# A decoder layer on one core: the Gram product in four 512-column matmuls over two slots, and the last product of the cross stage in two parts of two chunks

## Chip, cores and metric

The kernel runs on one core of one Trainium2 chip. The metric is the device time of one execution in microseconds; shown are the median of three runs and one profiled execution.

## What is computed

One decoder layer with normalisation behind each part, over 16 sequences of 64 rows of 512 values (1,024 rows in all, float32):

```python
x = layernorm(x + self_attention(x))          # 32 heads, 8 key heads, 4 bit weights
x = layernorm(x + cross(x, ctx))
x = layernorm(x + ffn(x))                     # ternary weights, hidden 2048
```

The change lies in the cross part, which is a linear attention with 8 heads of 64. Here it is with b sequences in pairs, 8 pairs of 2 x 64 tokens:

```python
qh = softmax(Wq @ q, over the 64 values of a head) * SCALE
kh = softmax(Wk @ k, over the 512 columns n)
context = einsum('bhdn,bhen->bhde', kh, Wv @ v)
out = Wo @ einsum('bhde,bhdn->bhen', context, qh) + bo
out = out / max(norm of out over its 64 rows, 1e-12) * g * sqrt(64)
```

With q the rows of x seen as 64 x 512 matrices and k = v = ctx, the kernel never forms Wv @ v. It takes the Gram product of ctx with exp of the key logits (gm), multiplies it by a folded matrix u of Wv and Wo (nb), scales rows by the key sums into m_sb, and multiplies m_sb with the query weights (ob).

## The kernel before, in words

Three stages follow each other: attention (to about 570 us of the profile), cross (`cross_block`, about 585 to 849 us) and feed-forward (from about 849 us). The change touches `cross_block` alone.

The cross stage handles 8 tiles of 128 rows, a tile being two sequences (batches b = 0 and 1). A tile has 8 slots, four per batch; slot n has s = n modulo 8, b = s // 4, t = s modulo 4. `schedule` (L951) calls `slot` for n = 0 to 64 + LATE - 1 on every engine, so each engine has a fixed order of instructions written out by hand, and engines meet through semaphores alone. `live(n, lag, ALL)` is true when the step that stands `lag` slots behind has work. `tile_at(n, steady, last)` (L943) gives the tile whose step is due in slot n: in the steady state `steady` counts slots from that tile's own first slot (a number of 8 or more is a later tile's slot), and the last tile uses `last` slots after slot 64 instead, since nothing else is left there.

In slot n the engines do this, in this order:

- TensorE (PE): ql, the query logits of step n, 2 matmuls of 512 columns in float16 (L1026), which waits until VectorE has shifted the ones before (`q_shifted`), as ql has one buffer; kl, the key logits of step n + 1, 2 matmuls (L1003), two buffers; the Gram part of step n - 2 (L1058), 4 matmuls of 128 columns in float32, each recorded as two, the two halves in column halves of the array; 4 transposes of e_k of step n - 1 into trk (L1068); 4 transposes of p_q of step n - 3 into trp (L1075), which waits for the copy of trp of the step before; if t = 2, the m product of g_t and u into nb (L1087); one chunk of ob, 2 matmuls of 512 columns (L1014), in slots 3 to 6; the norm product (L1100) in slot 0, where the tile's squares are summed into nb; and the spread product (L1108) in slot 3, which writes the inverse norm over all columns of nb.
- VectorE (DVE): k_neg, the maximum of kl (L1148); q_rcp (L1152); k_bias (L1156); q_max (L1160); p_q, the shifted logits (L1163); q_sum of the step before (L1172); if t = 2, r_k and two instructions for m_sb (L1184), which wait for the m product; then ss in slot 0, y (L1200) in slot 4, the norm statistics (L1205) in slot 6 and their end (L1210, L1212) in slot 7.
- ScalarE (ACT): the p_t copy of trp (L1244); the exponential e_k (L1252); if t = 1, the copy g_t of gm (L1258); the e_t copy of trk (L1264); the exponential of p_q (L1269); the split of the other batch's rows into two float16 parts (L1231, L1234) in slots 0 and 5; two bias passes o_sb and sq over ob (L1278, L1279) in slot 7; a scaling of the next rows (L1224) in slot 4.
- GpSimd (POOL): p_q times q_rcp (L1313); its part of the splits in slots 1 and 5 (L1301, L1305); the inverse root and its widening (L1322, L1325) in slot 1; z (L1332) in slot 5; rstd (L1337) in slot 7; the normalised rows (L1342) in slot 0.
- SyncE (SP): loads of the context columns c_t, once `g_done` says that their buffer is free (L966), then x and ctx rows of the next tile (L960, L962), and x_res (L970), in one queue.

The tuples at L877 to L880 hold these places as (steady, last). Behind slot 64 the last tile's four ob chunks all stand in one slot, the feed-forward scales are worked out in slots 64, 66 and 68 on VectorE (`ffn_scales`, L1120) with two small PE steps in slots 65 and 67 (L1033, L1036), and VectorE quantises four chunks of feed-forward weights in slots 68 to 71 (L854, L862).

Of the kernel before, what the change touches and what calls it, by code (L numbers as in the profile page):

```python
# [52 lines left out]
def live(n, lag, steps):  # L53

    return not isinstance(n, int) or 0 <= n - lag < steps
# [811 lines left out]
def cross_block(nc, ins, keep, x1_dram):  # L867
# [8 lines left out]
    NQ = SLOTS - 2  # L876
    LATE = 13  # L877
    ATTEND, SQUARE, NORM, SPREAD, REST, ADD, STATS, SCALE, LAST = ((3, 3), (7, 4), (8, 5), (11, 7), (12, 8), (13, 9),
                                                                   (14, 10), (15, 11), (16, 12))
    ROOT = (9, 6)  # L880
    with ExitStack() as ctx:
# [115 lines left out]
        def _(pe):  # L997
# [21 lines left out]
            def slot(i, s, n):  # L1019
# [18 lines left out]
                if isinstance(n, int) and n == 1:  # L1038
# [6 lines left out]
                    last.then_inc(m["folded"], 1)  # L1045
                if live(n, 2, ALL):
                    bk, tk = ((s - 2) % SLOTS) // NT, (s - 2) % NT
                    pe.wait_ge(m["kt_copied"], n - 1)
                    if s == 2:
                        pe.wait_ge(m["ct_in"][0], 16 * i + 16)  # L1050
                    elif s == 6:
                        pe.wait_ge(m["ct_in"][1], 16 * i + 16)
                    if tk == 0:
                        reached(pe, m["g_copied"], seq)
                    for r in range(NT // 2):
                        for half in range(2):
                            j = half * (NT // 2) + r
                            last = nc.tensor.matmul(gm[half * XD:(half + 1) * XD, tk * P:(tk + 1) * P],  # L1058
                                                    c_t[:, bk, j * XD:(j + 1) * XD],
                                                    e_t[:, bk, j, tk * P:(tk + 1) * P],  # L1060
                                                    start=(r == 0), stop=(r == NT // 2 - 1))
                    if tk == NT - 1:
                        last.then_inc(m["g_done"], 1)
# [7 lines left out]
                if live(n, 3, ALL):  # L1071
# [5 lines left out]
                    last.then_inc(m["q_turned"], 1)  # L1077
                if t == 2 and live(n, NT, ALL):
                    if isinstance(n, int) and n == NT + 2:
                        pe.wait_ge(m["u_done"], 1)  # L1080
                    pe.wait_ge(m["g_copied"], seq)
                    if s == 2:
                        reached(pe, m["ss_copied"], i - 1)
                    else:
                        reached(pe, m["attended"], i - 1)
                    for c in range(NT):
                        last = nc.tensor.matmul(nb[:, c * P:(c + 1) * P], g_t[:, c * P:(c + 1) * P],  # L1087
                                                u[:, c * P:(c + 1) * P], start=True, stop=True)
                    last.then_inc(m["m_done"], 1)
                for c in range(NT):  # L1090
                    j = tile_at(n, ATTEND[0] + c, ATTEND[1])
                    if j is not None:
                        attend(j, c)
# [22 lines left out]
        def _(dve):  # L1116
# [26 lines left out]
            def slot(i, s, n):  # L1143
# [25 lines left out]
                if live(n, 1, ALL):  # L1169
# [3 lines left out]
                                            AX.X, ALU.add).then_inc(m["q_summed"], 1)  # L1173
                if t == 2 and live(n, NT, ALL):
                    seq = 2 * i + b
                    reached(dve, m["m_scaled"], seq - 1)
                    nc.vector.reciprocal(r_k[:], z_k[:, 1 - b, :]).then_inc(m["r_k_done"], 1)
                    dve.wait_ge(m["m_done"], seq)
                    dve.wait_ge(m["r_k_done"], seq)
                    j = (seq - 1) // 2  # L1180
                    reached(dve, m["o_done"], j - 1)
                    for h in range(2):
                        rows = slice(h * XD, (h + 1) * XD)
                        last = nc.vector.tensor_tensor(  # L1184
                            m_sb[rows, j % 2, 1 - b, :, :],
                            nb[rows, :].rearrange("p (c o) -> p c o", c=NT)[:, :, h * XD:(h + 1) * XD],
                            r_k[rows, :, None].to_broadcast([XD, NT, XD]), ALU.mult)
                    last.then_inc(m["m_scaled"], 1)
# [31 lines left out]
        def _(act):  # L1220
# [15 lines left out]
            def slot(i, s, n):  # L1236
# [10 lines left out]
                if live(n, 0, ALL):  # L1247
                    act.wait_ge(m["k_biased"], n + 1)
                    reached(act, m["k_turned"], n - 1)
                    if t == 0:  # L1250
                        reached(act, m["r_k_done"], 2 * i + b - 1)
                    nc.scalar.activation(e_k[:, s % 2, :], kl[:, n % 2, :], ACT.Exp, bias=k_bias[:], scale=k_scale,  # L1252
                                         accum_out=z_k[:, b, t:t + 1]).then_inc(m["k_exped"], 1)
                if t == 1 and live(n, NT, ALL):
                    seq = 2 * i + b
                    act.wait_ge(m["g_done"], seq)
                    reached(act, m["m_done"], seq - 1)
                    nc.scalar.activation(g_t[:], gm[:], ACT.Copy).then_inc(m["g_copied"], 1)  # L1258
                if live(n, 1, ALL):
# [7 lines left out]
                if live(n, 0, ALL):  # L1267
                    act.wait_ge(m["q_shifted"], n + 1)
                    nc.scalar.activation(p_q[:, n % NQ, :], p_q[:, n % NQ, :], ACT.Exp,  # L1269
                                         scale=wq_scale).then_inc(m["q_exped"], 1)  # L1270
                if s == 0 and live(n, 0, ALL):
                    split(i, 1)
# [370 lines left out]
```

## Time and profile before

| what | value |
|---|---|
| median of 3 runs | 1028.14 us (1026.6 to 1030.48) |
| profiled execution, its own time | 1029.62 us |
| its span | 1027.7 us |
| PE busy, share of the span | 930.8 us, 91% |
| DVE, ACT, POOL busy | 772.6, 627.4, 508.9 us |
| mean granted TensorE clock | 0.972 |

The span runs from the first to the last instruction, and all starts are counted from the span's start. A timeline row gives the start, the busy time, the engine, the line of the kernel, the operation with output and inputs, the number of instructions merged, and in brackets how long the engine sat idle before it and what released it. Busy times of neighbours overlap, so the distance between two starts says what an instruction costs its engine in a row of others. PEclk is the granted TensorE clock as a share of 2.4 GHz, and 0.50 is 1.2 GHz.

### The profile page before, as it was taken

The page shows a single profiled execution, that of the slowest core. Times are in us where ns is not written, and L with a number is a line of the kernel's source. Part 1 is how long each engine was busy: PE and PEld are TensorE (multiplying, and loading weights), DVE is VectorE, ACT ScalarE, POOL GpSimd, SP SyncE. Part 2 cuts the span into 40 slices and gives each one's busy share as a digit, 9 for nine tenths or more (in the row PEclk, how much of TensorE's full clock was granted, in tenths as well). Part 3 has the DMA queues.
Part 4 walks back from the last instruction along what each step waited for, and adds up shares of the span by engine and source line. Part 5 has one row for each costly group of instructions (what it writes and reads, how often), then busy time and mean ns, then how long its engine had stood idle before and what let it go on. Part 6 is the DMA issues. An engine that isn't in the chain of part 4 may idle for free. (4 is left out here: it accounts for less than half of the span.)

```text
span 1027.7 us, 24340 instructions
## 1 busy us (share of the span) xinstructions
PE 930.8 (91%) x9038; PEld 613.0 (60%) x9038; DVE 772.6 (75%) x1495; ACT 627.4 (61%) x1598; POOL 508.9 (50%) x420
## 2 busy tenths in 40 slices
PE   0559999999999999999999599999999949999997
PEld 0557767767777777777776155555555534444443
DVE  6679989999668777867676288888888846866544
ACT  2367878878666666666666278888888714343200
POOL 1458878878622233222322144557765569964000
PEclk9889999999999999999999789999999978999999
DMA  8745555453212232213101131111100004431011
GB/s 323 242 146 168 159 196 156 162 156 84 66 43 83 86 119 86 91 31 119 43 12 33 42 108 42 33 42 38 41 32 28 16 10 127 140 93 52 1 41 41
DMA packets 46803, 90.74 MB, mean 88 GB/s; under 512 B 6048, under 2 KB 12064, under 8 KB 46688
## 3 DMA queue, kind: packets, MB, share of 16 engines
q1 hardware_dynamic: 45008, 87.76, 26.9%
q8 instruction: 73, 1.20, 0.5%
q10 hardware_dynamic: 1680, 1.44, 0.4%
q14 instruction: 42, 0.34, 0.1%
HBM read 84.82 MB, written 4.36 MB: 87 GB/s over the span
## 5 line engine op out<-in xcount | busy, mean ns | idle before, releaser
L462 PE MATMUL pj<-keep_xt_hi,keep_weights 128*128 128x128 f16 x2560 | 234.2, 222 | 27.5 <-PEq L68 11.8
L462 PEld LDWEIGHTS pj<-keep_xt_hi,keep_weights 128*128 128x128 f16 x2560 | 197.8, 99 | 48.2 <-issue 41.7
L462 PE MATMUL pj<-keep_xt_lo,keep_weights 128*128 128x128 f16 x1280 | 225.8, 222 | 0.0
L815 POOL TENSOR_TENSOR rot<-by_cos,by_sin 128x640 f32<-128x640 f32 x64 | 108.4, 1694 | 234.7 <-DVE by_sin L569 234.7
L532 PE MATMUL oacc<-keep_weights,c_hi 128*128 128x512 f16 x512 | 153.4, 381 | 2.5 <-DVE c_lo L678 2.5
L742 ACT ACTIVATE by_sin<-pj 64x256 f32<-64x256 f32 (+1 forms) x256 | 110.6, 432 | 40.2 <-PE pj L462 35.2
L462 PEld LDWEIGHTS pj<-keep_xt_lo,keep_weights 128*128 128x128 f16 x1280 | 127.1, 99 | 0.0
L767 ACT ACTIVATE probs<-probs,neg_max 128x64 f32<-128x64 f32 x256 | 85.9, 336 | 28.4 <-DVE neg_max L658 23.8
L1313 POOL TENSOR_TENSOR p_q<-p_q,q_rcp 128x512 f32<-128x512 f32 x64 | 66.8, 1043 | 67.1 <-DVE q_rcp L1152 63.2
L532 PE MATMUL oacc<-keep_weights,c_lo 128*128 128x512 f16 x256 | 97.5, 381 | 0.0
L854 POOL TENSOR_SCALAR keep_below<-keep_raw,keep_thr 128x512 bf16<-128x512 f32 x44 | 78.6, 1797 | 25.9 <-DVE keep_ternary L862 25.2
L532 PEld LDWEIGHTS oacc<-keep_weights,c_hi 128*128 128x128 f16 x512 | 46.0, 98 | 49.1 <-DVE c_lo L678 3.1
L678 DVE TENSOR_TENSOR c_lo<-pv,c_hi 128x512 f16<-128x512 f32 x64 | 43.7, 683 | 40.2 <-ACT c_hi L776 39.9
L567 DVE TENSOR_TENSOR by_cos<-pj,keep_cos 128x256 f32<-128x256 f32 (+1 forms) x128 | 61.8, 483 | 13.2 <-ACT by_sin L742 13.2
L569 DVE TENSOR_TENSOR by_sin<-by_sin,keep_sin 128x256 f32<-128x256 f32 (+1 forms) x128 | 69.3, 541 | 0.0
L1252 ACT ACTIVATE e_k<-kl,k_bias,keep_xfac 128x512 f32<-128x512 f32 x64 | 49.9, 780 | 30.6 <-DVE k_bias L1156 30.4
L688 DVE TENSOR_TENSOR qk_lo<-rot,qk_hi 128x640 f16<-128x640 f32 x64 | 63.7, 995 | 1.5 <-ACT qk_hi L784 1.4
L1514 ACT ACTIVATE h_hi<-h 128x512 f16<-128x512 f32 x32 | 20.2, 630 | 65.0 <-DVE h L1459 65.0
L776 ACT ACTIVATE c_hi<-pv 128x512 f16<-128x512 f32 x64 | 38.0, 594 | 34.4 <-PE pv L545 33.6
L805 POOL TENSOR_TENSOR keep_weights<-keep_ffn_in,keep_weights 128x512 f16<-128x512 f32 x30 | 42.8, 1427 | 19.9 <-ACT keep_weights L729 19.2
L471 PE MATMUL pj<-keep_weights,keep_xt_hi 128*128 128x128 f16 x512 | 51.5, 223 | 0.0
L824 POOL TENSOR_TENSOR probs<-probs,rcp 128x256 f32<-128x256 f32 x64 | 46.8, 732 | 9.4 <-DVE rcp L671 9.4
(216 smaller groups left out, 2412.1 us busy)
## 6 DMA issues: line engine op xcount, KB each, us to landing
keep_weights<-in_w_int SPq DMA_DIRECT2D x28, 640.0 KB, 5.5
keep_raw<-in_ffn_w SPq DMA_DIRECT2D x48, 256.0 KB, 2.7
keep_ffn_in<-scale_scratch SPq DMA_DIRECT2D x30, 256.0 KB, 3.5
keep_ffn_in<-in_ffn_w SPq DMA_DIRECT2D x24, 256.0 KB, 3.7
keep_wqk_lo<-scale_scratch SPq DMA_DIRECT2D x15, 256.0 KB, 4.2
keep_x_out<-scale_scratch SPq DMA_DIRECT2D x14, 256.0 KB, 3.2
keep_wqk_hi<-in_ffn_w SPq DMA_DIRECT2D x12, 256.0 KB, 3.6
keep_wqk_lo<-in_ffn_w SPq DMA_DIRECT2D x12, 256.0 KB, 4.2
```

The source lines that it names most:

```text
L462: last = nc.tensor.matmul(pj[:, out:out + HD], w[:, g, k, at:at + HD], xs[:, k * P:(k + 1) * P], start=(k == 0 and part == 0), stop=(k == ...
L471: last = nc.tensor.matmul(pj[:, V_AT:V_AT + HD], xs[:, k * P:(k + 1) * P], w[:, g, k, QK:PC], start=(k == 0 and part == 0), stop=(k == KT ...
L532: last = nc.tensor.matmul(o_ps(t), cs[:, m % 2, cols], w[:, g, h, PC:WC], start=(g == 0 and h == 0 and part == 0), stop=(g == GROUPS - 1 a ...
L567: nc.vector.tensor_tensor(by_head(by_cos[:, a:b]), by_head(pj[:, at:at + b - a]), cos[:, None, :].to_broadcast(shape), ALU.mult)
L569: last = nc.vector.tensor_tensor(by_head(by_sin[:, a:b]), by_head(by_sin[:, a:b]), sin[:, None, :].to_broadcast(shape), ALU.mult)
L688: nc.vector.tensor_tensor(qk_lo[:], rot[:], qk_hi[:], ALU.subtract).then_inc(qk_split, 1)
L742: nc.scalar.activation(by_sin[to:to + HALF, a:b], pj[of:of + HALF, at:at + b - a], ACT.Copy).then_inc(swapped, 1)
L767: last = nc.scalar.activation(probs[:, cols], probs[:, cols], ACT.Exp, bias=neg_max[:, h:h + 1], accum_out=psum_row[:, h:h + 1])
L815: nc.gpsimd.tensor_tensor(rot[:].rearrange("p (b h q) -> p h b q", b=2, h=GH + 1), by_cos[:].rearrange("p (h b q) -> p h b q", h=GH + 1, b=2),
L854: on.tensor_scalar(keep["below"][:, q % BELOW, :], keep["raw"][:, q % RAW, :], keep["thr"][:, 3 + matrix:4 + matrix], None, ALU.is_lt).the ...
L1252: nc.scalar.activation(e_k[:, s % 2, :], kl[:, n % 2, :], ACT.Exp, bias=k_bias[:], scale=k_scale, accum_out=z_k[:, b, t:t + 1]).then_inc(m ...
L1313: nc.gpsimd.tensor_tensor(p3, p3, q_rcp[:, :, None].to_broadcast([P, XH, XD]), ALU.mult).then_inc(m["q_normed"], 1)
```

## The change

The four Gram parts of a batch, one per slot with 4 matmuls of 128 columns, become two: one part in the next batch's slot t = 1 and one in t = 2, each with 2 matmuls of 512 columns over all four steps of the batch. The g_t copy moves from slot t = 1, ahead of the e_t copy, to slot t = 2, behind the exponential of p_q. The m product and r_k and m_sb move from t = 2 to t = 3. The ob chunks stand in slots 4 and 6, two in each, where they stood one each in slots 3 to 6. Every later step of a tile moves by one slot (ATTEND to LAST and ROOT), and LATE grows from 13 to 14. The waits on `kt_copied`, `ct_in` and `g_copied` for Gram are taken once per batch.

```diff
--- before.py
+++ after.py
@@ -874,10 +874,10 @@
     SLOTS = 2 * NT
     ALL = SLOTS * TILES
     NQ = SLOTS - 2
-    LATE = 13
-    ATTEND, SQUARE, NORM, SPREAD, REST, ADD, STATS, SCALE, LAST = ((3, 3), (7, 4), (8, 5), (11, 7), (12, 8), (13, 9),
-                                                                   (14, 10), (15, 11), (16, 12))
-    ROOT = (9, 6)
+    LATE = 14
+    ATTEND, SQUARE, NORM, SPREAD, REST, ADD, STATS, SCALE, LAST = ((4, 4), (8, 5), (9, 6), (12, 8), (13, 9), (14, 10),
+                                                                   (15, 11), (16, 12), (17, 13))
+    ROOT = (10, 7)
     with ExitStack() as ctx:
         sb = lambda name, shape, dt: ctx.enter_context(nc.sbuf_tensor(name, shape, dt))
         ps = lambda name, shape, dt: ctx.enter_context(nc.psum_tensor(name, shape, dt))
@@ -1043,23 +1043,17 @@
                             last = nc.tensor.matmul(nb[half * XD:(half + 1) * XD, cols], wv[:, cols], wo[:, cols],
                                                     start=True, stop=True)
                     last.then_inc(m["folded"], 1)
-                if live(n, 2, ALL):
-                    bk, tk = ((s - 2) % SLOTS) // NT, (s - 2) % NT
-                    pe.wait_ge(m["kt_copied"], n - 1)
-                    if s == 2:
-                        pe.wait_ge(m["ct_in"][0], 16 * i + 16)
-                    elif s == 6:
-                        pe.wait_ge(m["ct_in"][1], 16 * i + 16)
-                    if tk == 0:
-                        reached(pe, m["g_copied"], seq)
-                    for r in range(NT // 2):
-                        for half in range(2):
-                            j = half * (NT // 2) + r
-                            last = nc.tensor.matmul(gm[half * XD:(half + 1) * XD, tk * P:(tk + 1) * P],
-                                                    c_t[:, bk, j * XD:(j + 1) * XD],
-                                                    e_t[:, bk, j, tk * P:(tk + 1) * P],
-                                                    start=(r == 0), stop=(r == NT // 2 - 1))
-                    if tk == NT - 1:
+                if t in (1, 2) and live(n, NT, ALL):
+                    bk, r = 1 - b, t - 1
+                    if r == 0:
+                        pe.wait_ge(m["kt_copied"], NT * seq)
+                        pe.wait_ge(m["ct_in"][bk], 16 * ((seq - 1) // 2) + 16)
+                        reached(pe, m["g_copied"], seq - 1)
+                    for half in range(2):
+                        j = half * (NT // 2) + r
+                        last = nc.tensor.matmul(gm[half * XD:(half + 1) * XD, :], c_t[:, bk, j * XD:(j + 1) * XD],
+                                                e_t[:, bk, j, :], start=(r == 0), stop=(r == NT // 2 - 1))
+                    if r == NT // 2 - 1:
                         last.then_inc(m["g_done"], 1)
                 if live(n, 1, ALL):
                     pe.wait_ge(m["k_exped"], n)
@@ -1075,11 +1069,11 @@
                         last = nc.tensor.transpose(trp[:, j * P:(j + 1) * P],
                                                    p_q[:, (n - 3) % NQ, j * P:(j + 1) * P], ident[:])
                     last.then_inc(m["q_turned"], 1)
-                if t == 2 and live(n, NT, ALL):
-                    if isinstance(n, int) and n == NT + 2:
+                if t == 3 and live(n, NT, ALL):
+                    if n == NT + 3:
                         pe.wait_ge(m["u_done"], 1)
                     pe.wait_ge(m["g_copied"], seq)
-                    if s == 2:
+                    if s == 3:
                         reached(pe, m["ss_copied"], i - 1)
                     else:
                         reached(pe, m["attended"], i - 1)
@@ -1088,7 +1082,7 @@
                                                 u[:, c * P:(c + 1) * P], start=True, stop=True)
                     last.then_inc(m["m_done"], 1)
                 for c in range(NT):
-                    j = tile_at(n, ATTEND[0] + c, ATTEND[1])
+                    j = tile_at(n, ATTEND[0] + c // 2 * 2, ATTEND[1])
                     if j is not None:
                         attend(j, c)
                 j = tile_at(n, *NORM)
@@ -1171,7 +1165,7 @@
                     reached(dve, m["q_inverted"], n - 1)
                     nc.vector.tensor_reduce(q_sum[:], p_q[:, (n - 1) % NQ, :].rearrange("p (h d) -> p h d", h=XH),
                                             AX.X, ALU.add).then_inc(m["q_summed"], 1)
-                if t == 2 and live(n, NT, ALL):
+                if t == 3 and live(n, NT, ALL):
                     seq = 2 * i + b
                     reached(dve, m["m_scaled"], seq - 1)
                     nc.vector.reciprocal(r_k[:], z_k[:, 1 - b, :]).then_inc(m["r_k_done"], 1)
@@ -1251,11 +1245,6 @@
                         reached(act, m["r_k_done"], 2 * i + b - 1)
                     nc.scalar.activation(e_k[:, s % 2, :], kl[:, n % 2, :], ACT.Exp, bias=k_bias[:], scale=k_scale,
                                          accum_out=z_k[:, b, t:t + 1]).then_inc(m["k_exped"], 1)
-                if t == 1 and live(n, NT, ALL):
-                    seq = 2 * i + b
-                    act.wait_ge(m["g_done"], seq)
-                    reached(act, m["m_done"], seq - 1)
-                    nc.scalar.activation(g_t[:], gm[:], ACT.Copy).then_inc(m["g_copied"], 1)
                 if live(n, 1, ALL):
                     bk, tk = ((s - 1) % SLOTS) // NT, (s - 1) % NT
                     act.wait_ge(m["k_turned"], n)
@@ -1268,6 +1257,11 @@
                     act.wait_ge(m["q_shifted"], n + 1)
                     nc.scalar.activation(p_q[:, n % NQ, :], p_q[:, n % NQ, :], ACT.Exp,
                                          scale=wq_scale).then_inc(m["q_exped"], 1)
+                if t == 2 and live(n, NT, ALL):
+                    seq = 2 * i + b
+                    act.wait_ge(m["g_done"], seq)
+                    reached(act, m["m_done"], seq - 1)
+                    nc.scalar.activation(g_t[:], gm[:], ACT.Copy).then_inc(m["g_copied"], 1)
                 if s == 0 and live(n, 0, ALL):
                     split(i, 1)
                 j = tile_at(n, *SQUARE)
```

## Rows read from the trace of the kernel before

**Rows 1.** Windows: slots 1 to 23, one steady tile; columns engine busy, PEclk, DMA share, GB/s
```profile
589.54:671.06 81.52, 77.25 (x565) 46.14 (x565) 70.25 (x156) 67.53 (x135) 40.28 (x37) 0.95 0.19 61
730.50:760.21 29.71, 28.58 (x209) 17.11 (x209) 25.99 (x61) 24.73 (x50) 19.06 (x17) 1.00 0.12 37
```

**Rows 2.** Timeline, PE, slot 4 of a steady tile; columns start, busy, instructions, idle before
```profile
745.44 0.38 PE L1026 MATMUL ql<-keep_wqk_hi,xs 128*128 128x512 f16 x1
...
745.87 0.38 PE L1003 MATMUL kl<-cs,keep_wqk_hi 128*128 128x512 f16 x1
...
746.39 0.66 PE L1058 MATMUL gm<-e_t,c_t 128*64 128x128 f32 x8
746.98 0.66 PE L1068 MATMUL trk<-keep_ident,e_k 128*128 128x128 f32 x4
747.47 0.60 PE L1075 MATMUL trp<-keep_ident,p_q 128*128 128x128 f32 x4
748.00 1.08 PE L1014 MATMUL ob<-p_t,m_sb 128*64 128x512 f32 x4
749.02 0.39 PE L1026 MATMUL ql<-keep_wqk_hi,xs 128*128 128x512 f16 x1
```

**Rows 3.** Timeline, PE, slots 0 to 3 of the same tile
```profile
730.50 0.38 PE L1026 MATMUL ql<-keep_wqk_hi,xs 128*128 128x512 f16 x1 [0.48 <-DVE p_q L1163]
...
732.89 0.63 PE L1075 MATMUL trp<-keep_ident,p_q 128*128 128x128 f32 x4 [0.20 <-ACT p_t L1244]
733.36 0.95 PE L1100 MATMUL nb<-keep_half_of,sq 128*128 128x2 f32 x8
734.17 0.38 PE L1026 MATMUL ql<-keep_wqk_hi,xs 128*128 128x512 f16 x1
...
739.97 1.06 PE L1087 MATMUL nb<-u,g_t 128*128 128x128 f32 x8
740.87 0.38 PE L1026 MATMUL ql<-keep_wqk_hi,xs 128*128 128x512 f16 x1
...
744.44 1.16 PE L1108 MATMUL nb<-keep_ident,rn_wide 128*128 128x128 f32 x8
```

**Rows 4.** Timeline, PE, the drain behind the last tile
```profile
826.00 1.06 PE L1087 MATMUL nb<-u,g_t 128*128 128x128 f32 x8
...
828.62 3.65 PE L1014 MATMUL ob<-p_t,m_sb 128*64 128x512 f32 x16
```

**Rows 5.** Timeline, DVE, slots 2, 6 and 7 of the same tile
```profile
741.07 0.86 DVE L1184 TENSOR_TENSOR m_sb<-nb,r_k 64x256 f32<-64x256 f32 x2 [0.94 <-PE nb L1087]
...
756.18 0.86 DVE L1184 TENSOR_TENSOR m_sb<-nb,r_k 64x256 f32<-64x256 f32 x2 [0.84 <-PE nb L1087]
...
758.66 0.68 DVE L1160 TENSOR_REDUCE q_max<-ql 128x8 f32<-128x512 f32 x1
```

**Rows 6.** Timeline, ACT, the same tile and the first slot after it
```profile
731.01 0.67 ACT L1278 ACTIVATE o_sb<-ob,keep_bo 128x512 f32<-128x512 f32 x1
...
732.15 0.59 ACT L1244 ACTIVATE p_t<-trp 128x512 f32<-128x512 f32 x1
...
733.86 0.74 ACT L1269 ACTIVATE p_q<-p_q,keep_xfac 128x512 f32<-128x512 f32 x1
...
735.80 0.60 ACT L1244 ACTIVATE p_t<-trp 128x512 f32<-128x512 f32 x1
...
747.67 0.60 ACT L1264 ACTIVATE e_t<-trk 128x512 f32<-128x512 f32 x1 [1.04 <-PE trk L1068]
748.17 0.71 ACT L1269 ACTIVATE p_q<-p_q,keep_xfac 128x512 f32<-128x512 f32 x1
...
760.10 0.72 ACT L1269 ACTIVATE p_q<-p_q,keep_xfac 128x512 f32<-128x512 f32 x1
```

**Rows 7.** Windows, the end of the attention stage; columns as in rows 1
```profile
560.21:563.62 3.41, 1.66 (x16) 0.97 (x16) 1.63 (x3) 1.61 (x3) 1.62 (x2) 0.93 0.02 5
563.62:567.03 3.41, 3.41 (x16) 1.40 (x14) 1.08 (x3) 1.43 (x8) 0.32 (x1) 0.57 0.00 0
```

## The prediction

> **What bounds the kernel now.** The windows come first, because they show whether a stage has one bound. The edit touches only the cross stage. In a steady tile of it TensorE (PE) is busy 28.58 of 29.71 us, VectorE (DVE) 25.99, ScalarE (ACT) 24.73, GpSimd (POOL) 19.06, at full granted clock [rows 1]. So PE has the least room, but DVE and ACT stand close behind, and what PE would save can return as waits. The timeline of PE comes next, read from start to start, since the busy times overlap. A slot is one step of the schedule, eight to a tile; slot numbers below are n modulo 8, and a slot starts with its first ql matmul. ql takes 0.43 us, kl 0.43 plus 0.09 on entering the Gram product (0.52), Gram 0.59, the k transposes 0.49, and ob 1.02 [rows 2]. The q transposes take 0.53 ahead of ob [rows 2] and 0.47 ahead of the norm product; norm takes 0.81, the m product 0.90, spread 1.00 [rows 3]. That is 1.82 for what every slot has (0.43, 0.43, 0.49, 0.47) and, with 8 Gram parts at 0.68, 4 ob at 1.08, 2 m, norm and spread, 14.6 + 5.4 + 4.3 + 1.8 + 0.8 + 1.0 = 27.9 us of PE work in a tile. The other 1.8 us of the period are waits, such as the 0.48 for p_q and the 0.20 for the p_t copy [rows 3]. They are counted as time in which an instruction starts later than its neighbours allow, so they exceed PE's idle time.
>
> **What the Gram edit costs.** Of a batch's four slots, each with two pairs of 128 columns, it makes two slots with one pair of 512 columns each; columns and passes stay the same, and what goes is the fixed cost of each stretch. No row shows Gram in that form, but ob is the same form to the element (128 partitions, 64 wide weights, 512 columns, two halves side by side): one pair takes 1.02 [rows 2]. Two slots at 0.09 + 1.02 replace four at 0.68: 2.22 for 2.72, so 1.0 us less per tile. Were the halves not side by side, the pair would cost nearly double, yet ob's rows already exclude that. Its bounds are 0.7 and 1.4 less.
>
> **What the ob edit costs.** Eight chunk matmuls stay. Sixteen instructions in one stretch take 3.65 busy [rows 4], four take 1.08 [rows 2]: each further pair costs (3.65 - 1.08)/3 = 0.86. Two slots of two pairs cost 2 x (0.06 + 1.02 + 0.86) = 3.9 for 4.3: 0.4 to 0.5 less. PE's work falls by about 1.45 to 26.4 us per tile. In a slot without Gram I take no entry cost from kl into the k transposes, since the entry shows where 64 wide weights begin (0.53 against 0.47 ahead of ob too); its bounds are 0 and 0.09, four times a tile, half of them covered by waits.
> The Trainium skill, "TensorEngine Tiling (Array Packing)", Tiling Modes, says that changing the tiling mode drains the engine. It would count stretches of 64 wide weights, twelve a tile before and six after, and give the same 1.4 us.
>
> **What returns as waits.** Everything behind Gram moves by a slot, and now the slots are uneven. I follow the steady tile with the offsets of the rows.
> Slot 7, then slot 0. The m product ends slot 7 and holds DVE: m_sb starts 1.10 after m (739.97 to 741.07) [rows 3, 5], which is 0.20 into slot 0. The norm statistics still follow m_sb, as they did in slot 6, where m_sb to q_max took 2.48; the next ql then came 1.55 after q_max (758.66 to 760.21) [rows 1, 5]. So the ql of slot 1 can start 0.20 + 2.48 + 1.55 = 4.23 after that of slot 0. Before, an ob of 1.02 stood behind m in slot 6 and covered part of this. Now slot 0 holds neither ob, Gram nor norm, only 1.82: PE waits 2.4 us.
> Slot 1. The squares join the split of slot 0 on ACT. The p_q exponential starts 1.44 after q_max (758.66 to 760.10), with split 1.94 to the next copy (733.86 to 735.80), the two bias passes add 1.14 (731.01 to 732.15), and the transposes into trp start 0.74 after the p_t copy that frees it (732.15 to 732.89) [rows 3, 5, 6]. That is 2.68 + 1.44 + 1.94 + 1.14 + 0.74 = 7.94, or 3.71 into slot 1, where PE arrives at 0.43 + 0.43 + 0.09 + 1.02 + 0.49 = 2.46: a wait of 1.25. Norm, queued behind, goes late with it.
> Slot 3. In slot 2 the k transposes start at 1.97 (0.43 + 0.43 + 0.09 + 1.02, the wide Gram pair now ahead of them), their copy 0.69 later (746.98 to 747.67), the exponential 0.50 after that copy's start (748.17) [rows 2, 6]. The exponential, 0.71 busy, holds ACT for about 0.6, and the g_t copy, now last in the slot, for 0.5 like the copy just named, so the p_t copy starts at 4.26 and trp at 5.0. That is 2.1 into slot 3 for 1.35: a wait of 0.74, and m stands behind it. Moving g_t frees the old place in slots 1 and 5 (0.5 each), but the copy itself isn't free. Slots 4 to 7 hold 4.8, 2.9, 4.9 and 2.7 us of PE work, 15.2 together, where DVE's share at 26 us for eight slots is some 13 and ACT's 12; the two long ones come first, so I let these four wait for nothing.
> The waits are 2.4 + 1.25 + 0.74 = 4.4 for 1.8, so the period becomes 26.4 + 4.4 = 30.8: 1.1 us longer in spite of less work. POOL gains a root in slot 2 where its last step sat in slot 0; I cost it at nothing, as POOL is idle 10.6 us a tile [rows 1]. SP's rows for the next tile now queue behind a g_done some 2 us later; ACT scales them two slots on, so that is cover too. If either cover failed, slot 3 or 5 would wait a further 1 to 2 us.
>
> **The sum.** The first three tiles took 81.5 us from slot 1 on [rows 1]. They lack parts of the chain (no squares until slot 16, no statistics until slot 23), while tile 0 runs at DVE's pace; walked in the same way they give 80.1, so -1.4, with bounds -4 and +1. Then four periods at +1.13 are +4.5, and the last tile's first seven slots +1.5 (slot 7, left out, had 0.4 of gain). The drain: Gram's two parts and one slot more put the last m product some 1.4 later after the last ql. But ob then starts 2.0 after m (1.10 to m_sb and some 0.9 for it), where it took 2.62 (826.00 to 828.62) [rows 4], because a small matmul for the feed-forward scales stood between them; in the new order it stands ahead of m. In my walk ob starts 0.75 late. In all -1.4 + 4.5 + 1.5 + 0.75 = +5.4 us. The profiled execution took 1029.6 with a span of 1027.7, so it would take 1035.0; it stood 1.5 above the median of the runs, and from 1028.1 I get 1033.5.
>
> **Rivals.**
> The waits don't grow, and PE is the bound after all: -1.45 x 8 + 0.75 = -11, 1017. For it: PE at 28.6 of 29.7. Against: the 2.48 and 1.55 in DVE's row are a chain that no slack covers. It decides from the point where m_sb to the next ql fits into slot 0's PE work.
> Only slot 0 waits, ACT having room: 28.85 a period, 1020.5. It decides if the p_t copy of slot 1 starts 1.25 sooner. ACT is idle 5 us a tile, but not there.
> Waits between these, near 3.2 a tile: no change, 1028.
> The clock falls. In 560.21 to 563.62 PE was busy 1.66 of 3.41 us, and the granted clock of the next 3.4 us was 0.57, so mostly at 1.2 GHz [rows 7]. Slot 0 would be busy 1.8 of 4.2 us. A low stretch as long takes up to 1.7 us of PE work a tile, part of it inside slot 1's wait: 0.3 to 1.7, in six tiles 2 to 10 more, 1040. Against: whether so short a gap does it inside a busy stage, no row shows.
> The Trainium skill, "TensorE: Matmul & The Clock Gate", Part 1, says that the clock follows recent activity of the engine, which speaks against a schedule with a hole in it.
> The edit doesn't do what it says: the Gram halves go one after the other, 0.86 x 4 a tile, 1050. ob speaks against it.
>
> **How the numbers follow.** About 0.5% (5.1 us) is what a measurement of this kernel can tell from no change. Forecast 0.50 (its own range 1030 to 1037; 0.30 beyond 1033.3, 0.20 inside), clock 0.20, no change 0.10, slot 0 only 0.13 (0.08 below 1023), full gain 0.05, halves in turn 0.02. Slower: 0.30 + 0.20 + 0.02 = 0.52; faster: 0.08 + 0.05 = 0.13; same: 0.35. The range leaves out the full gain, half of slot 0 only, the upper clock case and the halves: 1022 to 1041.
>
> **What would show it.** PE's timeline: slot 0 at 4.2 us with an idle of about 2 before ql, released by p_q; trp of slot 1 waiting about 1.2 for p_t; trp of slot 3 about 0.7; a Gram stretch at 1.02, two ob pairs at 1.9; a period of 30.8; the windows with PE busy near 27 of it. A period under 29.5, or the ql of slot 1 with no wait, makes me wrong; a granted clock under 1.00 between 600 and 820 us means the clock's rival.

## The result and the profile after

The median is 1038.99 us (6 runs, 1036.46 to 1041.98) beside 1029.85 us for the kernel before (6 runs, 1026.6 to 1031.41): the ratio is 1.0094 [1.0076, 1.0113], so it is slower by some 9 to 10 us. The forecast was +5.4.

The page of the profiled execution (1040.91 us by its own time), its span, busy times and granted clock:

```profile
span 1038.8 us, 23573 instructions
PE 925.7 (89%) x8654; PEld 601.0 (58%) x8654; DVE 773.3 (74%) x1495; ACT 628.1 (60%) x1598; POOL 509.6 (49%) x420
PEclk9889999999999999999999699999999968999999
```

PE has 384 instructions and 5 us of busy time less, and the kernel takes longer. The windows tell where, as in [rows 1]: two tiles, the drain (from the last ql to the first tx of the feed-forward), and stretches around two falls of the clock.

```profile
core 0: us, PE busy (x) PEld busy (x) DVE busy (x) ACT busy (x) POOL busy (x), PEclk, DMA share, GB/s
667.67:698.51 30.84, 26.80 (x163) 15.20 (x161) 26.09 (x62) 24.79 (x50) 18.96 (x17) 1.00 0.12 34
729.34:761.76 32.42, 28.38 (x162) 15.57 (x160) 26.07 (x62) 24.78 (x50) 18.96 (x17) 0.95 0.11 33
821.18:860.28 39.10, 22.85 (x103) 14.08 (x102) 16.88 (x44) 7.74 (x14) 18.34 (x15) 0.67 0.04 12
734.60:738.50 3.90, 2.82 (x20) 1.80 (x21) 2.45 (x6) 3.88 (x9) 3.57 (x4) 1.00 0.00 0
738.50:742.90 4.40, 4.40 (x17) 1.71 (x17) 3.75 (x10) 1.95 (x5) 4.30 (x4) 0.61 0.00 0
824.00:827.40 3.40, 0.74 (x5) 0.50 (x5) 3.14 (x11) 2.61 (x5) 1.04 (x1) 1.00 0.01 2
827.40:830.80 3.40, 3.40 (x13) 1.78 (x13) 0.25 (x2) 0.43 (x1) 3.19 (x3) 0.55 0.00 0
```

In the first, an undisturbed tile (no stretch of it ran below the full clock), PE works 26.80 us where it worked 28.58 [rows 1], and the tile is 1.1 us longer. The second has the same work and a low clock in it. The table below gives each slot's length, from its first ql to the next, in us. The forecast's slot 1 is its 3.71 up to trp, 0.47 for trp and 0.81 for norm:

```
slot                 0     1     2     3     4     5     6     7    sum
before, steady     3.67  2.83  3.87  4.57  3.58  3.58  4.49  3.12  29.71
forecast           4.23  4.99   -     -    4.8   2.9   4.9   2.7   30.8
after, 667.67      4.23  4.98  2.89  3.45  4.69  2.90  5.06  2.64  30.84
after, 729.34      4.23  4.98  4.48  3.44  4.69  2.90  5.06  2.64  32.42
after, 761.76      4.23  5.29  2.89  3.45  4.69  2.90  5.05  2.65  31.15
```

PE's timeline of slots 0 to 4 of the tile at 667.67, which answers to [rows 2, 3], is to be read from start to start:

```profile
671.90 0.38 PE L1026 MATMUL ql<-keep_wqk_hi,xs 128*128 128x512 f16 x1 [2.33 <-DVE p_q L1157]
...
672.55 0.38 PE L1003 MATMUL kl<-cs,keep_wqk_lo 128*128 128x512 f16 x1
672.85 1.08 PE L1054 MATMUL gm<-e_t,c_t 128*64 128x512 f32 x4
673.86 0.65 PE L1062 MATMUL trk<-keep_ident,e_k 128*128 128x128 f32 x4
675.60 0.63 PE L1069 MATMUL trp<-keep_ident,p_q 128*128 128x128 f32 x4 [1.08 <-ACT p_t L1238]
...
680.42 0.38 PE L1003 MATMUL kl<-cs,keep_wqk_lo 128*128 128x512 f16 x1
680.64 0.60 PE L1062 MATMUL trk<-keep_ident,e_k 128*128 128x128 f32 x4
681.86 0.63 PE L1069 MATMUL trp<-keep_ident,p_q 128*128 128x128 f32 x4 [0.62 <-ACT p_t L1238]
...
685.05 1.94 PE L1014 MATMUL ob<-p_t,m_sb 128*64 128x512 f32 x8
686.92 0.49 PE L1102 MATMUL nb<-keep_ident,rn_wide 128*128 128x128 f32 x2
```

The three waits stand where the forecast had them, with its releasers: 2.33 idle ahead of the ql of slot 1, 1.08 ahead of trp in slot 1, 0.62 ahead of trp in slot 3 (2.4, 1.25 and 0.74 in the forecast). A Gram pair takes 1.01 (672.85 to 673.86), two ob pairs 1.87 (685.05 to 686.92). From kl to trk in a slot without Gram it is 0.22, as between two other matmuls: no entry cost there, the value taken. The rule that the prediction cites from the Trainium skill, "TensorEngine Tiling (Array Packing)", Tiling Modes, fits these rows at the entry, since the 0.09 stands where 64 wide weights begin; what leaving such a stretch costs, the rows do not separate from the price of its first pair (1.01, where a further pair takes 0.86).

DVE's timeline from the m product on, which answers to [rows 5], is the chain behind the first wait:

```profile
667.88 0.86 DVE L1178 TENSOR_TENSOR m_sb<-nb,r_k 64x256 f32<-64x256 f32 x2
668.76 0.70 DVE L1199 BATCH_NORM_STATS2 stats<-z 128x6 f32<-128x512 f32 x1
669.49 0.69 DVE L1142 TENSOR_REDUCE k_neg<-kl 128x1 f32<-128x512 f32 x1
...
670.35 0.68 DVE L1154 TENSOR_REDUCE q_max<-ql 128x8 f32<-128x512 f32 x1
671.06 0.69 DVE L1157 TENSOR_TENSOR p_q<-ql,q_max 128x512 f32<-128x512 f32 x1
```

DVE is never idle here, but its work of slot 0 begins only behind m_sb and the statistics; PE, which had its own 1.8 us done at 669.6, stands still.

**What was not in the sum.** In the tile at 729.34 PE's timeline has one stretch at the 1.2 GHz level:

```profile
738.98 0.63 PE L1003 MATMUL kl<-cs,keep_wqk_hi 128*128 128x512 f16 x1
739.40 0.63 PE L1003 MATMUL kl<-cs,keep_wqk_lo 128*128 128x512 f16 x1
739.96 1.98 PE L1054 MATMUL gm<-e_t,c_t 128*64 128x512 f32 x4
741.87 0.88 PE L1062 MATMUL trk<-keep_ident,e_k 128*128 128x128 f32 x4
```

kl stands 0.42 apart for 0.21, the Gram pair takes 1.91 for 1.01, and slot 2 becomes 1.6 longer. Ahead of it stood the waits of 2.33 and 1.08; PE was busy 2.82 of 3.90 us, and then the granted clock was 0.61 over 4.4 us. The same waits stand in five steady tiles, and three of them have such a stretch. The tiles at 761.76 and 792.91 have one each inside slot 1, where the wait for p_t hides all but 0.3. PE's timeline of the drain:

```profile
824.62 0.63 PE L1069 MATMUL trp<-keep_ident,p_q 128*128 128x128 f32 x4 [0.63 <-ACT p_t L1238]
827.29 0.27 PE L1033 MATMUL kl<-keep_ident,s_peak 128*1 128x128 f32 x1 [2.04 <-DVE s_peak L1123]
827.49 1.80 PE L1054 MATMUL gm<-e_t,c_t 128*64 128x512 f32 x4
...
835.22 2.08 PE L1081 MATMUL nb<-u,g_t 128*128 128x128 f32 x8
838.25 5.18 PE L1014 MATMUL ob<-p_t,m_sb 128*64 128x512 f32 x16 [0.95 <-DVE m_sb L1178]
...
846.71 1.05 PE L1094 MATMUL nb<-keep_half_of,sq 128*128 128x2 f32 x8 [2.19 <-ACT sq L1273]
...
860.28 1.08 PE L1397 MATMUL tx<-keep_ident,keep_x_rows 128*128 128x128 f32 x4 [6.76 <-PEq L881]
```

PE waits 2.04 for s_peak (busy 0.74 of 3.40 us), and then runs Gram, the transposes, norm, m and most of ob at 1.2 GHz: ob takes 5.18 for 3.65 [rows 4]. Last ql to first tx is 39.10, where it was 32.89.

Between the two profiled executions the span grew by 11.1. The cross stage, from slot 1 to the last ql, took 234.21 for 226.98: +7.2, of which the three low stretches are 1.6 + 0.3 + 0.3 = 2.2, and 5.0 is at full clock. The drain is +6.2. This execution is one of the three slower ones of the six. The attention stage, where no code differs, ended 2.6 earlier. The rest is 0.2.

### The profile page after: what moved, and what is told of

It reads as the page before. It is cut to its first block and busy times, and to the rows that moved or that the text cites. A ratio compares the mean times of both kernels' runs of the same rounds, so it can differ in the third digit from the quotient of the medians.

```text
span 1038.8 us, 23573 instructions
## 1 busy us (share of the span) xinstructions
PE 925.7 (89%) x8654; PEld 601.0 (58%) x8654; DVE 773.3 (74%) x1495; ACT 628.1 (60%) x1598; POOL 509.6 (49%) x420
```

## The experiments

**One half of the change alone.** `e1_gram_alone` undoes the pairing of ob; `e2_ob_alone` is the kernel before with that pairing alone.

```diff
 e1_gram_alone, on the kernel after
-                    j = tile_at(n, ATTEND[0] + c // 2 * 2, ATTEND[1])
+                    j = tile_at(n, ATTEND[0] + c, ATTEND[1])
 e2_ob_alone, on the kernel before
-                    j = tile_at(n, ATTEND[0] + c, ATTEND[1])
+                    j = tile_at(n, ATTEND[0] + c // 2 * 2, ATTEND[1])
```

> The Gram edit with its shift by one slot, the four ob chunks one to a slot as before (slots 4 to 7). Queue theory (waits made by where m, the statistics, the squares and the g_t copy now stand): the ob chunk behind m in slot 7 covers 1.0 us of the m_sb chain, so slot 0 takes 3.15 us instead of 4.23; slot 1 still 5.0, because ACT's split and squares still share slot 0; slot 3 still 3.4. Period 30.2 us against 30.8 of the whole change and 29.7 of the kernel before: about 1033 to 1036. Rival (the narrow or wide ob stretches decide, TensorE's own work is the bound): TensorE's work is 0.45 us a tile more than in the whole change, so the period would rise to 31.3. Clock: the hole in slot 0 is 1.3 us instead of 2.4, so a granted clock under 1.00 between slots 0 and 1 should be rarer or absent.

> The kernel before with the ob chunks in pairs in slots 3 and 5, nothing shifted, Gram as before. Queue theory: slot 6 ends with m and no ob behind it, so slot 7 takes 4.2 us (m_sb, statistics, k_neg to p_q) instead of 3.1; ob costs 0.4 less; the sum is a period of 30.3 us, 0.6 over the kernel before: +3 to +4 us, 1032 to 1034. Rival (TensorE's work is the bound, fewer stretches of 64 wide weights help): period 29.3, 1025.

e1 took 1032.44 us, 1.0024 [1.0011, 1.0037], at a period of 30.03: slot 0 is 3.12, but slot 1 keeps its 4.98. The Gram edit alone costs. Pairing ob adds 0.8 a tile: slot 0 grows by 1.1, as no ob chunk stands behind m any more, and slots 4 to 7 together shrink by 0.3. The low clock was not absent: one steady tile of e1 has a slot 2 of 4.54, behind waits of 1.21 and 1.08. e2 took 1041.83, 1.0116 [1.0097, 1.0135]: more than the whole change. Its period was 30.52 (slot 3 at 5.43) with no low stretch in the stage, +4.4 in all, where +3 to +4 had been expected. The rest of the miss lies in the drain, here the window from its last ql to the first tx in its profile:

```profile
819.89:858.64 38.75, 20.91 (x112) 14.37 (x109) 18.10 (x46) 8.39 (x16) 19.52 (x15) 0.67 0.02 8
```

38.75 for 32.89, at a clock of 0.67, in a kernel whose drain holds the same instructions as before. Its wait for e_t there is 2.00 where before had 0.88. So the 6 us in the drain needn't be the price of the Gram parts put there: the clock fell behind a longer hole in the old order, too.

**Matmuls that only fill holes.** Nobody reads what they compute: they write banks that are overwritten before anyone reads them, so only PE's time changes.

```diff
 e8_drain_fill, on the kernel after, ahead of the small product L1033
+                if n == ALL:
+                    for _ in range(8):
+                        nc.tensor.matmul(gm[:], wqk_hi[:, 0, 0:P], wqk_hi[:, 0, :], start=True, stop=True)
 e3_fill: the same, and 8 in slot 0 of each tile from tile 1 on
 e12_fill_more: the same 8 in slot 64, 2 and 6 in slot 0, and 4 into nb in the wait of slot 1 of tiles 2 to 7
```

> The whole change with 8 added matmuls in slot 64 alone, where TensorE waited 2.0 us for the feed-forward scale. Clock theory: the drain, last ql to first transpose of the feed-forward stage, takes 33.2 us instead of 39.1, in all runs; the steady tiles keep their holes and an occasional low stretch. The whole change's runs lay in two groups, near 1037 and near 1041; only the lower one should be left, 1035 to 1037.5. Rival (the drain is longer because Gram's parts and one more slot are in it): the drain stays at 39 or gets longer by up to 1 us.

> The whole change, with 8 float16 matmuls of 512 columns added in each slot 0 from tile 1 on and in slot 64, written to gm while nobody uses it: they are outside of what the reference needs and change no value. They take 8 x 0.215 = 1.7 us in a wait of 2.3 us. Queue theory plus clock theory: no slot gets longer (period 30.83), the granted clock stays 1.00 from the first Gram product to slot 64, the three stretches at 1.2 GHz in the middle of the stage and the one in the drain vanish: 4 to 6 us less than the whole change in its profile, so 1033 to 1036. If the clock did not matter, or fell for another reason: no difference to the whole change. If TensorE's work were the bound: 1.7 us a tile more, 1050.

> The whole change, order untouched, with added matmuls in the holes of slot 0 (2 and 6), slot 1 (4, into nb, tiles 2 to 6) and slot 64 (8); no value changes. Clock theory: no stretch under full clock from the first Gram product to slot 64, all steady periods 30.83, drain 33.2, last ql 4.6 to 4.7 us later after slot 1 than in the kernel before: 5 to 6 us slower than the kernel before, ratio 1.005, which is what the queues alone cost. If the order of the queues costs more than that even at full clock: ratio 1.008 or more.

PE's timeline of e8 in the drain, and its window:

```profile
828.28 1.89 PE L1074 MATMUL gm<-keep_wqk_hi 128*128 128x512 f16 x8
830.48 0.27 PE L1033 MATMUL kl<-keep_ident,s_peak 128*1 128x128 f32 x1 [0.31 <-DVE s_peak L1126]
830.68 1.08 PE L1054 MATMUL gm<-e_t,c_t 128*64 128x512 f32 x4
...
834.97 1.16 PE L1084 MATMUL nb<-u,g_t 128*128 128x128 f32 x8
```

```profile
824.37:857.56 33.19, 18.68 (x112) 11.87 (x110) 16.88 (x44) 7.71 (x14) 18.30 (x15) 0.81 0.04 13
```

With the hole filled, everything from Gram to ob runs at 2.4 GHz (Gram 1.01 for 1.73), and the drain is 33.19: 5.9 less than after, and 0.3 over before. But this one profile does not show that the filling did it. e6, described below, has no filling, and in its profile the same wait of 2.04 for s_peak stands in the same place:

```profile
825.70 0.27 PE L1033 MATMUL kl<-keep_ident,s_peak 128*1 128x128 f32 x1 [2.04 <-DVE s_peak L1123]
825.89 1.08 PE L1054 MATMUL gm<-e_t,c_t 128*64 128x512 f32 x4
...
832.29 3.65 PE L1014 MATMUL ob<-p_t,m_sb 128*64 128x512 f32 x16 [0.95 <-DVE m_sb L1178]
```

```profile
822.30:825.70 3.40, 0.72 (x6) 0.42 (x5) 3.09 (x11) 2.72 (x6) 1.04 (x1) 1.00 0.01 2
825.70:829.10 3.40, 3.40 (x21) 1.83 (x21) 0.76 (x6) 0.60 (x1) 3.08 (x3) 1.00 0.00 0
```

The clock stayed at 1.00, and e6's drain took 33.21. So the fall behind this hole comes in some executions and not in others. The rival that the longer drain is the price of the Gram parts in it is out all the same, by e6 as much as by e8. e8's median, 1037.92, 1.0072 [1.0044, 1.0099], is only 1.1 lower than after's, and its four runs reach from 1033.5 to 1039.8 where 1035 to 1037.5 alone had been expected. e3 gave 1036.91, 1.0065 [1.004, 1.009]: it filled slot 0, but one low stretch stayed (slot 2 of 4.47, a tile of 32.42), behind waits of 0.60 and 1.08; slot 1's wait was still open. e12 filled that too: 1035.14, 1.0053 [1.0039, 1.0067], all six runs within 1034.8 to 1035.7. All of its cross stage ran at the full clock:

```profile
600.00:820.50 220.50, 209.60 (x1222) 115.30 (x1221) 187.25 (x429) 180.07 (x358) 128.00 (x116) 1.00 0.14 41
```

Every slot is as long as in the undisturbed tile of after, and the stage took 231.94, +5.0. The drain took 34.01 where 33.2 had been expected: behind the wait for sq, its last norm product ran at the low clock. So 1.0053 is, but for that, the queues, some 5.5 us, and the remaining 0.0041 of 1.0094, some 4 us, is the clock, as the filling moved no slot; the two intervals don't meet.

**The three waits one at a time.** `e7_stats_later` takes the statistics off slot 0, `e4_norm_home` the squares off slot 1, `e6_gt_first` puts g_t ahead of the e_t copy. All are on the kernel after.

```diff
 e7: LATE 15, ADD (14, 11), STATS (16, 12), SCALE (17, 13), LAST (18, 14)
 e4: SQUARE (7, 5), NORM (8, 6)
 e5_norm_fill: e4, with 2 + 4 filling matmuls in slot 0 and 8 in slot 64
 e6: the block of the g_t copy (t == 2) moved ahead of that of the e_t copy
```

> The whole change with the norm statistics of the tiles but the last in slot 0 instead of 7, their end and the normalised rows one slot later (and one slot more in the drain). Queue theory: m_sb is followed by k_neg directly, so slot 0 takes 3.50 instead of 4.23; slot 1 stays at 5.0, as ACT's chain there starts from the same q_max. Period 30.10: 3 to 4 us less than the whole change, about 1035 to 1036. Rival (ACT's squares and split set slot 0 too): slot 0 stays at 4.2.

> The whole change with the g_t copy ahead of the e_t copy in its slot t = 2, instead of at the end. Queue theory: in slot 2 g_t fits into ACT's wait for the k transposes (0.55 idle), so the p_t copy and trp of slot 3 come 0.48 sooner and slot 3 takes 2.96 instead of 3.45; nothing else moves. Period 30.35 for 30.83: 3 us less than the whole change, about 1036. Rival (slot 3 waits for POOL's p_q, or for the Gram pair): slot 3 stays at 3.45.

> The whole change with the squares and the norm product back in their old slots (7 and 0), all else shifted. Queue theory: ACT does the squares in slot 7, so in slot 1 the p_t copy starts 1.14 sooner and trp waits 0.1 instead of 1.25; norm fills 0.8 of the hole in slot 0, which stays 4.2 long for DVE's sake. Slot 1 falls from 5.0 to 3.05: period 28.9, 1.9 under the whole change and 0.8 under the kernel before: 1023 to 1027. Rival (the wait of slot 1 comes from DVE or from the wide Gram pair, not from the squares on ACT): slot 1 falls only by the 0.8 of norm, which slot 0 hides, period 30.0. Clock: the hole shrinks to some 1.0 to 1.5, so fewer low stretches.

> The kernel with squares and norm in their old slots, with 2 added matmuls ahead of the q transposes and 4 behind norm in each slot 0, and 8 in slot 64 (512 columns in float16 into gm, which nobody uses then; no value changes). Without them its profile had a slot 1 of 4.5 us in three tiles and slots 3 and 4 of 4.17 and 4.92 in two, with the granted clock at half there. Clock theory: with PE kept at work in the holes all tiles take the 28.9 us of the queue theory (4.2, 3.0, 2.9, 3.45, 4.7, 2.9, 5.1, 2.6), the drain 33.2: 8 us less than that kernel's profile, 1019 to 1022, clearly faster than the kernel before. Rival (those longer slots come from a queue, say POOL's splits): nothing changes, or slot 0 grows by the 1.3 us of the added matmuls, 1028 to 1036.

In e7 slot 0 became 3.57 (1035.07 us, 1.0051 [1.0031, 1.0071]), but the period was 30.48 where 30.10 had been expected: slot 4 grew by 0.3, behind a POOL whose rows step had moved by one slot, too. In e6 slot 3 became 2.96 to the digit; 1037.33, 1.0071 [1.0048, 1.0093], gained less than 0.49 a tile would give, as now each of the five steady tiles had a low stretch in slot 1 (5.29). Both did what was expected to their slot.

e4 gave 1028.37, 0.9986 [0.9965, 1.0007], at a period of 30.3 where 28.9 was expected. Slot 1 took 4.5 at a low clock in three tiles running, behind waits of 0.50 and 0.84 in slot 0, so e5 filled slot 0. The clock held at 1.00, slot 1 fell to 3.15, and the period was 29.96 all the same: slots 3 and 4 had grown to 4.18 and 4.92 (1029.18, 0.9986 [0.997, 1.0003]). The forecast of 1019 to 1022 was wrong. POOL's timeline of e5, from the end of slot 1 into slot 3, and then PE's in slot 3:

```profile
703.98 1.04 POOL L1316 TENSOR_TENSOR p_q<-p_q,q_rcp 128x512 f32<-128x512 f32 x1 [0.16 <-DVE q_rcp L1155]
705.10 1.16 POOL L1304 TENSOR_TENSOR cs<-keep_c_raw,cs 64x512 f16<-64x512 f32 x1
706.34 1.16 POOL L1308 TENSOR_TENSOR xs<-keep_x_raw,xs 64x512 f16<-64x512 f32 x1
707.60 2.08 POOL L1345 TENSOR_SCALAR keep_x_rows<-z,mv,rstd 128x512 f32<-128x512 f32 x1
709.65 1.04 POOL L1316 TENSOR_TENSOR p_q<-p_q,q_rcp 128x512 f32<-128x512 f32 x1
```

```profile
710.75 0.66 PE L1072 MATMUL trp<-keep_ident,p_q 128*128 128x128 f32 x4 [0.88 <-POOL p_q L1316]
```

POOL had been costed at nothing because it is idle 10.6 us a tile. It is, but here five of its steps stand in a row, 6.7 us without a gap, and p_q is the last. The wait in slot 1 that the change made had been its cover.

**Two of the three waits mended.** `e10_all_mended` has the squares in slot 7, g_t ahead of e_t, the normalised rows of POOL two slots later (slot 3 for 1), and the filling matmuls of e5. The statistics stay in slot 0 and with them its 4.22; they and the steps around them move in the drain alone. `e13_mended_no_fill` has no filling.

```diff
+    LATE = 16
+    ATTEND, SQUARE, NORM, SPREAD, REST, ADD, STATS, SCALE, LAST = ((4, 4), (7, 5), (8, 6), (12, 8), (13, 9), (14, 12),
+                                                                   (15, 13), (16, 14), (19, 15))
```

> The change with each of its waits taken away in turn: squares and norm in slots 7 and 0, the g_t copy ahead of e_t, the normalised rows of GpSimd in slot 3 instead of 1, and the added matmuls that keep TensorE at work in slot 0 (2 and 4) and slot 64 (8). In the run with norm home and added matmuls, slot 3 took 4.18 and slot 4 took 4.92 because trp waited 0.88 for p_q of GpSimd, which had split, rows and root in two slots in a row. Queue theory: slots of 4.2, 3.05, 2.9, 2.96, 4.7, 2.9, 5.06, 2.64, period 28.4, 1.3 under the kernel before, drain 33.2: 9 us less, ratio 0.990 to 0.993. Rival (GpSimd stays late for another reason, or the rows in slot 3 only push the wait to slot 4): period 29.2 or more, ratio 0.996 or more.

> The version with all waits mended (1023.6 us), without any added matmuls. Clock theory: slot 0 keeps a hole of 1.3 to 1.6 us and slot 64 one of 2, so the granted clock falls again in some executions; the full-clock periods stay at 28.72, each low stretch adds 0.3 to 1.6 us, the drain 0 to 6: median 1024 to 1029, with a wider spread than the 2.6 us of the filled one. If the added matmuls did nothing: 1023.6 with the same spread.

The window of a steady tile of e10:

```profile
697.39:726.11 28.72, 28.30 (x169) 15.65 (x166) 25.96 (x62) 24.68 (x50) 18.93 (x17) 1.00 0.13 40
```

A tile takes 28.72, 1.0 less than before, and the kernel 1023.64 us, 0.9936 [0.992, 0.9952]: faster than both. The 28.4 and 0.990 to 0.993 expected were missed by a little, as slot 3 took 3.17 for 2.96 and slot 1 3.15 for 3.05. Slot 4 was back at 4.69, and PE's timeline of that tile has no wait for POOL, which bears out the account of e5. e13 took 1024.95, 0.9946 [0.9929, 0.9963]; some of its tiles had a low stretch (29.84), so the filling is worth about 1 us there, within the intervals. It was not free: in slot 64 no hole behind trp was left for its 8 matmuls, and last ql to first tx was 33.92 with them and 32.42 without.

## Why the prediction was right, and where it was not

- **PE's work.** Gram pair 1.02 forecast and 1.01 measured, two ob pairs 1.88 and 1.87, no entry cost from kl into the transposes: confirmed by the rows.
- **The waits and the period.** 30.8 forecast, 30.84 measured. Each wait stood in its slot, behind its releaser, within 0.2 us, and each shrank when its cause was moved (e7, e4, e6), though in e7 and e4 other slots grew. e12 has the whole time of the queues without the clock: +5.5 where the sum said +5.4. That sum is partly luck, as the first three tiles gave -0.8 for -1.4, and the attention stage varies by more than that.
- **"These four wait for nothing".** Off by little: slot 6 took 5.06 for 4.9, its transposes starting 0.67 behind trk. Slots 4 to 7 sum to 15.29 for 15.2.
- **The drain, +0.75: the term that was mis-sized.** It measured 6.2 in the profiled execution. At the full clock up to ob it is 0.3 (e6 and e8), so the order of the work was followed rightly, and the step that failed is that the durations of [rows 4], read at 2.4 GHz, were carried over as certain to a stretch behind a longer hole: 2.04, where the longest ahead of ob had been 1.26 in before. The hole alone does not decide it: 1.57 in the same place, in e1, brought none (drain 33.19), and 2.04 in e6 brought none either (33.21).
- **The clock: a rival at 0.20 that was part of the truth.** It was priced for the middle of the stage alone, at 2 to 10 us. There it took 2.2, in three of six tiles, at 0.3 to 1.6 each for the 0.3 to 1.7 priced; all of it together is about 4 us of the 9.7. The median of 1038.99 shows its share: it lies above the forecast's own 1030 to 1037 and nearer to this rival's 1040. By the prediction's own sign (a granted clock under 1.00 between 600 and 820 us; it was 0.98) the rival holds, and by its period of 30.8 the forecast does. Both were at work. The evidence against it, that no row showed a fall inside a busy stage after so short a gap, said only that the trace of before had no such gap. The rule named beside it, from the Trainium skill, "TensorE: Matmul & The Clock Gate", Part 1, that the clock follows recent activity, agrees with this stretch: 2.82 of 3.90 us busy, then 0.61. It does not tell where the clock falls: e6's drain had 0.72 of 3.40 busy, and then 1.00.
- **The other rivals.** Full gain, slot 0 only and no change are out, since the period grew by 1.1 and slot 1 has its wait. Halves in turn: the Gram pair at 1.01 excludes it.
- **POOL at nothing.** It held for this change, but only under slot 1's new wait: the prediction named spare time where it needed a place in the queue.

**What stays open.** How often each low stretch comes: the runs of after lie in two groups (1036.5 to 1037.1 and 1040.9 to 1042.0), and so do those of e6 (1033.6 to 1035.4 and 1039.3 to 1040.4). The profiled run of after is of the upper group and has the long drain, that of e6 is of the lower group and has the short one; but e8's, at 1038.12, is not among the low ones and has the short drain. What tells the groups apart was not found, nor what decides whether the clock falls behind a given hole. Among the profiles, none of the five with a filled slot 64 (e3, e5, e8, e10, e12) has a low clock from there to ob, and three of the eight without it have one (after, e2, e4; not before, e1, e6, e7, e13), so what the filling is worth in the drain alone is not shown. That e7's slot 4 grew because of POOL is read from rows, not tested.

## What to carry to other kernels

Where engines meet in an order written by hand, cost a change slot by slot: what stands ahead of each releaser on its own engine, and what work the waiting engine has in that slot. Work saved on the busiest engine, or bunched, comes back as holes in the slots that lost it; the gain is there only once the other engines' steps are spread again (1.0094 with the holes, 0.9936 with two of them mended). Give a forecast that opens holes on PE a term for the clock, with a chance, in every stretch behind one, the drain too.

## What the runs showed of the hardware

- Behind short holes, in a stage that is otherwise dense, a stretch at 1.2 GHz came in some tiles and not in others. With waits of 2.33 and 1.08 us it came in three of after's five steady tiles, and in each of e6's five, always in slot 1; with 1.21 and 1.08 in one tile of e1, with 0.60 and 1.08 in one of e3, with 0.50 and 0.84 in three of e4. Behind 2.04 in the drain it came in after and not in e6.
- Matmuls that nobody reads, put into the holes, cost nothing where the hole was longer than they (all slots of e12 are within 0.01 of those of after's undisturbed tile) and gave back about 4 us; where the hole was gone they cost 1.5 us (the drain of e10); the spread of the runs fell from 5.5 to 0.9 us.
- The attention stage, unchanged in all kernels, ended up to 5 us apart between profiled executions (its first slot 1 at 586.97 in after, 589.54 in before, 592.02 in e3); a gain or loss of that size can't be read from two profiles' spans.
